# Sixteen drives of a selective scan on one engine, a depthwise convolution by diagonal matrices, and step sizes taken in two slots

## What was changed

All sixteen drives of a tile go to GpSimd; that of slot 0 stands behind the second part of the allocation of slots (its slot 14), that of slot 14 ahead of the first part (its slot 12). The x half of the input projection is computed by itself (two parts of eight matmuls), copied from PSUM to SBUF by ScalarE, and convolved by four diagonal matrices for each group of channels, which VectorE makes at the start in place of the products of weights and taps. The step sizes are taken from PSUM in slots 9 and 10, two channel groups in each, in place of all four in slot 10. A table load for exponentials and logarithms is also asked for in slot 8 of the round ahead of the first tile, and the second tile's tokens come one slot earlier.

```diff
-OWN = (0,)
-HELD = (9, 12, 13)
+HELD = (9, 13, 14)
...
 # GpSimd
-                if s == 1:
+                if s == 0:
                     pool.wait_ge(du_done, i + 1)
...
-                if s == 2:
-                    pool.wait_ge(own_drive, i + 1)
...
-                    if 0 <= g + 2 < STATES * TILES and by_pool(g + 2):
+                    if 0 <= g + 2 < STATES * TILES:
                         drives(g + 2)
...
 # TensorE
+            def project_x(n, b):
+                if b == 0:
+                    pe.wait_ge(h0_done, n + 1)
+                else:
+                    pe.wait_ge(conv_taken, n + 1)
...
+                for c in range(2):
+                    for k in range(KM):
+                        at = 2 * b + c
+                        mm = nc.tensor.matmul(F[:, c * w:(c + 1) * w].rearrange("p (a t) -> p a t", t=TOKENS), inw_x[:, k, at * P:(at + 1) * P],
+                                              h0[n % 3][:, k, 0:images(n), :], start=(k == 0), stop=(k == KM - 1))
+                mm.then_inc(x_d_done, 1)
...
                 for back in range(TAPS):
-                    nc.tensor.matmul(to.rearrange("p (a t) -> p a t", t=TOKENS)[:, :, back:], inw4[:, k, TAPS - 1 - back, c * P:(c + 1) * P],
-                                     h0[n % 3][:, k, 0:images(n), 0:TOKENS - back], start=(k == 0 and back == 0), stop=False,
-                                     skip_group_check=True)
+                    nc.tensor.matmul(to.rearrange("p (a t) -> p a t", t=TOKENS)[:, :, back:], diag_w[:, c, TAPS - 1 - back, :],
+                                     of[:, :, 0:TOKENS - back], start=(back == 0), stop=False, skip_group_check=True)
...
-                if front and s in (4, 5):
-                    convolve(n, 2, s - 4)
+                if front and s == 4:
+                    project_x(n, 1)
+                if front and s == 6:
+                    convolve(n, 2)
...
 # ScalarE
+            def copy_x_d(n, b):
+                act.wait_ge(x_d_done, 2 * n + b + 1)
+                if 2 * n + b > 0:
+                    act.wait_ge(conv_done, KI * n + 2 * b)
+                nc.scalar.activation(x_d[:, 0:2 * width(n)], F[:, 0:2 * width(n)], ACT.Copy).then_inc(x_d_copied, 1)
...
-                if mix and s == 8:
+                if s == 8 and (front or mix):
                     nc.scalar.preload_act_table_set("natural_log_exp_and_others")
-                if front and s == 10:
-                    for c in range(KI):
+                if front and s in (9, 10):
+                    for c in range(2 * (s - 9), 2 * (s - 8)):
                         take_dt(n, c)
...
+                if i + 2 < TILES and s == 14:
+                    copy_x_d(i + 2, 0)
...
 # VectorE
-            def set_up_conv(k):
+            def set_up_taps():
                 dve.wait_ge(conv_in, 16 * len(CONV_LOADS))
-                for a in range(TAPS):
-                    last = nc.vector.tensor_tensor(inw4[:, k, a, :], inw_x[:, k, :], convw[:, a, :], ALU.mult)
+                dve.wait_ge(ident_step, 2)
+                for c in range(KI):
+                    for a in range(TAPS):
+                        last = nc.vector.tensor_scalar(diag_w[:, c, a, :], ident[:], convw[:, c, a:a + 1], None, ALU.mult)
...
-            def drives(g):
-                i = g // STATES
-                dve.wait_ge(b_in[0], 16 * (i + 1))
-                dve.wait_ge(du_done, i + 1)
-                nc.vector.tensor_tensor(cut(drive[g % DRIVES], i), cut(du[i % 2], i),
-                                        b_row[:, 0:1, 0:width(i)].broadcast_to([P, KI, width(i)]), ALU.mult
-                                        ).then_inc(own_drive, 1)
...
-                    if 0 <= g + 1 < STATES * TILES and not by_pool(g + 1):
-                        drives(g + 1)
```

More of the change, by code:

```diff
@@ L131, in build @@
         patches = carve(KF * NP)
-        inw4 = carve(KM * TAPS * DI).rearrange("p (k a d) -> p k a d", k=KM, a=TAPS)
+        inw_x = carve(KM * DI).rearrange("p (k d) -> p k d", k=KM)
+        diag_w = carve(KI * TAPS * P).rearrange("p (c a d) -> p c a d", c=KI, a=TAPS)
+        x_d = carve(2 * N)
         xw = carve(KI * SPLIT).rearrange("p (c a r) -> p c a r", c=KI, a=3)
@@ L144, in build @@
         assert taken[0] <= ARENA
-        inw_x = arena[:, at_drive:at_drive + KM * DI].rearrange("p (k d) -> p k d", k=KM)
-        convw = arena[:, at_drive + 2 * KI * N:at_drive + 2 * KI * N + TAPS * DI].rearrange("p (a d) -> p a d", a=TAPS)
-        at_bias = at_drive + 2 * KI * N + TAPS * DI
+        at_bias = at_drive + 2 * KI * N
         bias, bias_rest = (arena[0:SPLIT, at_bias + q * DI:at_bias + (q + 1) * DI] for q in range(2))
@@ L155, in build @@
         xw_raw = sb("xw_raw", [P, KI, 1 + ROWS])
+        convw = sb("convw", [P, KI, TAPS])
         posb = sb("posb", [P, KM, TOKENS])
@@ L284, in build @@
         aexp_done = sem("aexp_done")
-        inw4_done = sem("inw4_done")
+        taps_done = sem("taps_done")
+        x_d_done = sem("x_d_done")
+        x_d_copied = sem("x_d_copied")
         mixer_setup = sem("mixer_setup")
@@ L310, in build @@
         drive_done = sem("drive_done")
-        own_drive = sem("own_drive")
         scan_done = sem("scan_done")
@@ L383, in build @@
         EMBED_LOADS = [(posb[:], pos), (tokb[:], b_tok), (clsb[:], cls_tok)]
-        CONV_LOADS = [(inw_x, w_in_x), (convw, conv_w.broadcast_to([P, TAPS, DI])),
+        CONV_LOADS = [(inw_x, w_in_x), (convw[:], conv_w),
                       (bias, conv_b.broadcast_to([SPLIT, DI]))]
@@ L394, in build @@
         FILLS = 6
[L396 to L401, removed]
         def scattered_by(t):
@@ L620, in drives @@
                 i, s = divmod(g, STATES)
-                if s == 1:
+                if s == 0:
                     pool.wait_ge(du_done, i + 1)
                 for q in range(2):
-                    if s == max(B_PARTS[q], 1):
+                    if s == B_PARTS[q]:
                         pool.wait_ge(b_in[q], 16 * (i + 1))
-                if s == 2:
-                    pool.wait_ge(own_drive, i + 1)
                 if s == 11 and i >= 1:
@@ L746, in project_patches @@
                 mm.then_inc(tok_done, 1)
-            def convolve(n, c, k):
-                if c == 0 and k == 0:
+            def project_x(n, b):
+                if b == 0:
                     pe.wait_ge(h0_done, n + 1)
-                if n == 0 and c == 0:
[L752 to L756, removed]
-                for back in range(TAPS):
-                    nc.tensor.matmul(to.rearrange("p (a t) -> p a t", t=TOKENS)[:, :, back:], inw4[:, k, TAPS - 1 - back, c * P:(c + 1) * P],
-                                     h0[n % 3][:, k, 0:images(n), 0:TOKENS - back], start=(k == 0 and back == 0), stop=False,
-                                     skip_group_check=True)
[L761 to L766, removed]
@@ new lines, in project_x @@
+                else:
+                    pe.wait_ge(conv_taken, n + 1)
+                if n == 0:
+                    pe.wait_ge(conv_in, 16 * len(CONV_LOADS))
+                w = width(n)
+                for c in range(2):
[3 more added lines that the diff above has]
+                                              h0[n % 3][:, k, 0:images(n), :], start=(k == 0), stop=(k == KM - 1))
@@ new lines, in project_x, with convolve @@
+                mm.then_inc(x_d_done, 1)
+            def convolve(n, c):
+                if c % 2 == 0:
+                    pe.wait_ge(x_d_copied, 2 * n + c // 2 + 1)
+                if n == 0 and c == 0:
+                    pe.wait_ge(taps_done, 1)
+                w, at = width(n), c % 2
+                to = F[:, at * w:(at + 1) * w]
+                of = x_d[:, at * w:(at + 1) * w].rearrange("p (a t) -> p a t", t=TOKENS)
+                for back in range(TAPS):
+                    nc.tensor.matmul(to.rearrange("p (a t) -> p a t", t=TOKENS)[:, :, back:], diag_w[:, c, TAPS - 1 - back, :],
+                                     of[:, :, 0:TOKENS - back], start=(back == 0), stop=False, skip_group_check=True)
+                if n == 0 and c == 0:
+                    pe.wait_ge(bias_split, 4)
+                    pe.wait_ge(one_rows_step, 4)
+                nc.tensor.matmul(to, bias_rows[:, c * P:(c + 1) * P], one_rows[:, 0:w], start=False,
+                                 stop=True, skip_group_check=True).then_inc(conv_done, 1)
@@ L918, in pieces @@
                 if front and s == 0:
-                    for k in range(KM):
-                        convolve(n, 1, k)
+                    convolve(n, 1)
                 if i == TILES - 1 and s == 2:
@@ L934, in pieces @@
                         shared_gate_up(t)
-                if front and s in (7, 8):
-                    convolve(n, 3, s - 7)
+                if front and s == 8:
+                    convolve(n, 3)
                 if back and not mix and s == 8:
                     shared_gate_up(t)
+                if front and s == 9:
+                    project_dt(n)
```

(38 more changed lines are left out.)

## What the kernel has to compute

```python
xz = einsum('btm,im->bti', x, W_in)               # 256 -> 2 x 512
x_d, z = split(xz, 2)
x_d = silu(depthwise_conv(x_d, conv_w, taps=4) + conv_b)
ssm_in = einsum('btd,kd->btk', x_d, W_x)          # dt_raw, 16 of B, 16 of C
delta = softplus(dt_raw * W_dt[:, 0] + b_dt)
A = -exp(A_log)
def step(h, (d_t, b_t, c_t, u_t)):                # over the 37 tokens
    h = exp(d_t * A) * h + d_t * b_t * u_t        # decay, drive
    return h, sum(h * c_t)                        # over the 16 states
y = (ys + D_param * x_d) * silu(z)
h = layernorm(x + y @ W_out.T)
# then: a router takes 8 of 32 experts per token, experts, a shared expert, a layer norm
```

## Where the time went without the edit

| what | value |
|---|---|
| time, median of three runs | 1116.27 us (1110.15 to 1117.84) |
| profiled execution: its own time, its span | 1112.38 us, 1110.6 us |
| busy in the span: PE, DVE, ACT, POOL | 974.4, 844.8, 656.8, 797.4 us |
| busy in 490 to 555 us (65 us): PE, DVE, ACT, POOL | 60.92, 62.20, 41.59, 57.33 us |
| same in 790 to 1110 us (320 us), the experts | 289.70, 153.28, 190.49, 187.50 us |
| scan of slot 0 begins in two neighbouring tiles | at 490.27 and 555.76 us |
| products of weights and taps at the start, DVE | 2.50 us at 11.73, 2.49 us at 14.57 |
| ACT table load at 36.92 us, ahead of the first logarithm | 1.28 us |

### Its profile

One profiled execution on the slowest core, in us unless ns is written; L12 is line 12 of the kernel. 1 busy time (PEld: TensorE's weight loads), 2 busy tenths in 40 slices (PEclk: granted clock), 3 DMA queues, 4 the chain that ended last, 5 costly groups with the idle time before them and its releaser, 6 DMA issues.

```text
span 1110.6 us, 16070 instructions
## 1 busy us (share of the span) xinstructions
PE 974.4 (88%) x4563; PEld 738.9 (67%) x4563; DVE 844.8 (76%) x1579; ACT 656.8 (59%) x1651; POOL 797.4 (72%) x839
## 2 busy tenths in 40 slices
PE   6799899999998998999899987755799999999990
PEld 5677576766667666667676654424588888878880
DVE  4579999999999999999999999974123555555554
ACT  2675766658475675746667475631366666666661
POOL 2335578898989989898898988866303776767675
PEclk8999999999999999999999998986899999999995
DMA  5699421213213131321302121177656888889883
GB/s 191 212 372 381 152 91 31 89 53 93 71 50 115 35 106 47 94 71 51 119 28 89 47 69 67 52 315 260 180 172 194 256 264 258 266 258 285 250 270 108
DMA packets 109782, 169.77 MB, mean 153 GB/s; under 512 B 14511, under 2 KB 93983, under 8 KB 109311
## 3 DMA queue, kind: packets, MB, share of 16 engines
q1 hardware_dynamic: 87487, 107.39, 29.6%
q0 software_dynamic: 16896, 41.80, 12.8%
q10 hardware_dynamic: 5312, 19.55, 5.4%
HBM read 91.72 MB, written 76.98 MB: 152 GB/s over the span
## 4 chain that ended last, share of the span: by engine, by line
PE 34%; DVE 25%; POOL 16%; issue 14%; ACT 5%; DMA 4%; SPq 2%; DVEq 0%; POOLq 0%; ACTq 0%
DVE arena L1402 15%; PE BC L996 11%; POOL arena L636 6%; PE Y L834 5%; POOL pool_dram L614 4%; PE F L758 3%; PE Y L990 3%; PE F L1010 3%; DMA mixer_own<-pool_dram 3%; PE K L1010 3%; DVE arena L1411 3%; PE D L1002 1%; PE K L859 1%; POOL gat L695 1%; ACT D L1127 1%
## 5 line engine op out<-in xcount | busy, mean ns | idle before, releaser
L1402 DVE TENSOR_TENSOR_SCAN arena<-D,arena 128x444 f32<-128x444 f32 (+1 forms) x352 | 350.2, 1036 | 15.9 <-ACT D L1127 10.6
L834 PE MATMUL Y<-arena,ident 128*128 128x444 f32 (+1 forms) x704 | 300.2, 551 | 49.2 <-DVE arena L1411 47.2
L695 POOL DMA_INDIRECT gat<-y_dram,slot_all x176 | 177.4, 1008 | 124.0 <-issue 101.6
L834 PEld LDWEIGHTS Y<-arena,ident 128*128 128x128 f32 x704 | 127.4, 194 | 145.3 <-DVE arena L1411 78.4
L1127 ACT ACTIVATE D<-mixer_own,aneg 128x216 f32<-128x216 f32 (+1 forms) x384 | 148.7, 423 | 122.8 <-DVE arena L1402 120.1
L614 POOL DMA_INDIRECT pool_dram<-hrow,slot_of x176 | 175.1, 995 | 48.1 <-issue 39.0
L636 POOL TENSOR_TENSOR arena<-mixer_own,gat 128x888 f32<-128x888 f32 (+1 forms) x90 | 163.0, 1823 | 37.2 <-DVE arena L1366 12.1
L1127 ACT ACTIVATE D<-arena,aneg 128x216 f32<-128x216 f32 x320 | 127.1, 433 | 104.0 <-DVE arena L1402 103.1
L1411 DVE TENSOR_TENSOR arena<-arena,BC 128x888 f32<-128x888 f32 (+1 forms) x176 | 184.6, 1049 | 4.7
L996 PE MATMUL BC<-arena,xt 128*128 x716 | 185.4, 382 | 0.0
L1647 DVE TENSOR_TENSOR hid<-silu_g,BC 128x128 f32<-128x128 f32 x179 | 51.6, 288 | 163.9 <-ACT silu_g L1263 163.2
(11 more groups left out here) (230 smaller groups left out, 1411.4 us busy)
## 6 DMA issues: line engine op xcount, KB each, us to landing
mixer_own<-pool_dram SPq DMA_DIRECT2D x179, 144.0 KB, 3.7
y_dram<-mixer_own SPq DMA_DIRECT2D x179, 128.0 KB, 2.8
pool_dram<-filler SPq DMA_DIRECT2D x5, 4176.0 KB, 30.3
gat<-b_dram ACTq DMA_DIRECT2D x20, 888.0 KB, 4.6
arena<-in_experts_dram SPq DMA_DIRECT2D x1, 7680.0 KB, 23.4
arena<-in_x_dram SPq DMA_DIRECT2D x10, 648.0 KB, 4.3
pool_dram<-filler SPq DMA_DIRECT2D x1, 4896.0 KB, 34.5
arena<-in_experts_dram SPq DMA_DIRECT2D x1, 4608.0 KB, 15.5
```

The source lines that it names most:

```text
L695: nc.gpsimd.indirect_dma_start(out=gat[0:r, k, b, :], out_offset=None, in_=y_rows[0:(blocks_by(t) - k) * P, :], in_offset=bass.IndirectOff ...
L834: mm = nc.tensor.matmul(Y[j][:, 0:w], ident[:], read[g % 3][:, j * w:(j + 1) * w], start=(s == 0), stop=(s == STATES - 1), skip_group_chec ...
L1402: nc.vector.tensor_tensor_scan(state[g % 2][:, lo:hi], D[b][:, 0:hi - lo], drive[g % DRIVES][:, lo:hi], 0.0, ALU.mult, ALU.add).then_inc(s ...
```

## A guess before measuring

From tile 2 GpSimd's loop was to bound the kernel at about 64.5 us; some 8 us from tiles 2 to 9, 3 in tile 1, 2 in tile 0, 4 at the start, 1 last: 18 us, so 1098 us, 1086 to 1111.

## Measured

Run time went up by 0.52%.

The changed kernel takes 1121.13 us (median of 16 runs, 1118.34 to 1122.57), the kernel before 1115.8 us (16 runs, 1110.15 to 1118.19): a ratio of 1.0052, with an interval of 1.0037 to 1.0067. The profiled execution took 1122.65 us, its span is 1120.9 us; that of before was one of its kernel's faster ones, so the two spans differ by 10.3 us and the medians by 5.3.

What follows compares the result with a forecast made beforehand.

Steps and rivals of the forecast that it cites:

- the slack could take the drive: GpSimd's loop from tile 2: its 2.1 us a tile waiting for router's weights absorbs the sixteenth drive's 1.90 us, leaving 65.2 us.
- the 0.6 and the few tenths expected back: GpSimd's loop: perhaps 0.6 us regained of a 1.63 us scatter, a few tenths from small operations held up beside VectorE's drive.
- VectorE's savings: VectorE's loop from tile 2: its 1.06 us drive, most waits for ScalarE and part of the softplus operation go.
- the waits for ScalarE: VectorE's loop: most of 5.1 and 4.1 us in seven tiles, 1.3 us a tile, should go.
- the softplus operation: On VectorE beside GpSimd's drive of slot 14: falls from 2.51 towards 1.15 us because that drive comes earlier.
- the prediction's figure for VectorE by itself: VectorE's loop from tile 2: with its savings together it could do a tile in about 62 us.
- The eight rounds that were to give 8 us: Tiles 2 to 9: with GpSimd's loop at about 64.5 us they give some 8 us instead of 28.
- the start and the first tiles: Start: 4 us from fewer tap products, a moved table load and earlier tokens; tile 0 gains 2 us, tile 1 about 3.
- Tile 1: Without scatters in tile 1, VectorE's saving holds there: about 3 us.
- The last tile: At the last tile: a gain of 1 us.
- The other side: GpSimd's late drives for slots 0 to 2 around the allocation: loop 0.7 us longer than before, 1122 us; slower 0.05.
- the eight fewer matmuls a tile: On TensorE: the eight fewer matmuls a tile are on no path.

## Afterwards

### Why the prediction was wrong

The prediction was 1098 us, 1086 to 1111; measured were 1121.1 us. It had the right two engines and drew the wrong conclusion from GpSimd's slack.

**The main cause.** The drive of slot 0 on GpSimd, behind the second part of the allocation, lengthens the round of a tile (from one tile's gating product to the next's). Put alone into the kernel before, it took the steady round from 65.49 to 67.21 us and the kernel to 1.0104 of its time; the whole change has the same round, 67.21 us. With that drive back on VectorE and the rest of the change kept, rounds took 65.81 us on average and the kernel 1112.0 us, 0.9981 of the kernel before.

**The step that failed: the slack could take the drive.** The prediction read that GpSimd waited 2.1 us a tile for the router's weights, set the drive's 1.90 us against it, and got a loop of 65.2 us, with other gains 64.5. But that wait lies ahead of the weights and the drive behind them. GpSimd starts on the weights' signal and reaches the drive of slot 0 27.7 us later; VectorE starts on that drive and reaches the next weights without a break. Work put between the signal and the drive lengthens the circle; the idle time at the other end doesn't shrink, as it is VectorE's part of the circle that it waits for. The trace shows it: 15.5 us of this wait in seven rounds after, 15.0 before. In four kernels with the drive of slot 0 on GpSimd the leg, from its first drive behind the weights to that of slot 0, was 26.92 to 27.71 us, and the round less this leg 39.59 to 39.60 us. The sum of GpSimd's work was forecast well: its busy time rose from 57.6 to 58.6 us a round (means of three rounds), 1.0 us, as the drive's 1.90 us less the 0.6 and the few tenths expected back. The place of the work was the error, and the round grew by 1.72.

**A misread row helped it.** The scan taken as that of slot 0 (555.76 us) was slot 1's; slot 0's begins at 551.42 us. GpSimd's first drive of the tile ended at 551.85 + 1.90 = 553.75 us in the same place of the old list, 2.3 us after the scan of slot 0 that would use a drive put there. Read rightly, that row gives the wait nearly as it came: 2.49 us were measured.

**A second wait that the prediction had no term for: GpSimd's product.** VectorE's savings were there: its own drive is gone, the waits for ScalarE too, the softplus operation takes 1.12 us in place of 2.51. VectorE's busy time fell from 62.7 to 60.4 us a round, and the round of 67.31 us less its two waits for GpSimd is 62.0 us, the prediction's figure for VectorE by itself. But the last sum of the softplus waits 2.84 us for a product that GpSimd makes, which comes at the same distance from the router's weights as before (549.65 less 527.79 is 21.9 us, 545.21 less 523.45 was 21.8), and the scan of slot 0 waits 2.49 us. Before, VectorE already came to that sum only 0.1 us after the product had ended:

```profile
523.28 0.17 DVE L1506 RECIPROCAL winv<-wsum 111x2 f32<-111x2 f32 x1
...
545.32 1.14 DVE L1377 SCALAR_TENSOR_TENSOR mixer_own<-arena,ln_small 128x888 f32<-128x888 f32 x1
...
551.42 2.05 DVE L1402 TENSOR_TENSOR_SCAN arena<-D,arena 128x444 f32<-128x444 f32 x2
```

```profile
543.14 2.07 POOL L643 TENSOR_TENSOR arena<-arena 128x888 f32<-128x888 f32 x1
```

So what VectorE saves ahead of that sum, on the waits for ScalarE and on the slow softplus operation, can't shorten the round: with the drive of slot 0 back on VectorE and these savings kept, the sum waited 2.83 us and the rounds were no shorter than before. The eight rounds that were to give 8 us cost 13.3 between the two profiled executions.

**Right in size, wrong in reason: the softplus operation.** It fell as forecast, but not because the drive of slot 14 moved. With that drive back behind the first part of the allocation the operation still took 1.12 us, since VectorE, rid of its waits for ScalarE, now comes to it first. The move itself cost 0.8 us a round: with it undone the round was 66.42 us and the kernel took 1114.6 us, 1.0012 of the kernel before. The prediction had counted it as a pure gain.

**Too high: the start and the first tiles.** 4 us at the start and 2 in tile 0 were forecast, 4.1 together were measured. Tile 1 was to gain 3 us and gained 0.25, as its next scan of slot 0 waits 2.15 us for GpSimd too; that it has no scatters doesn't help. The last tile gained 0.1 us, not 1. No run took the start's parts one by one.

**The other side was named and under-priced.** The prediction's way to a slower kernel was late drives around the allocation, with a loop 0.7 us longer and 1122 us. The loop got 1.72 us longer, and the start's 4.1 us made up for part of it. That its time lies so near the 1121.1 us measured is chance.

**Right:** the eight fewer matmuls a tile are on no path. TensorE's busy time fell from 60.8 to 58.5 us a round (means of three), and the kernel before with the drive of slot 0 moved alone, which has them all, has the same round of 67.21 us. (The new projection's two parts are four matmul calls each, which the trace shows as eight records; with sixteen calls of the convolution that makes 24 a tile in place of 32.)

### What to carry to other kernels

When two engines wait for each other once a round, slack is worth something only where it lies: before moving work, draw the circle (signal, work, signal, work) and ask on which leg the work lands, not how idle the engine is in sum. Then compare the start of the consumer that will read the moved result with the end of the producer's present work at that place; one such pair of rows decides more than busy shares. And after a saving on one engine, look for the next thing it waits for: here GpSimd's product ended 0.1 us before VectorE came to it, so that almost nothing saved ahead of it could count.

### What was not expected of the hardware

In the changed kernel an operation of 128x32 on GpSimd (L561) took 1.02 us where it took 0.22 in another run. It ran from 541.02 to 542.04 us, beside VectorE's softplus operation of 540.84 to 541.96 us, which reads two tensors from SBUF. With the drive of slot 14 back behind the allocation's first part it came at 535.00 us, ahead of the softplus operation, and took 0.22. With one scatter moved ahead of the router's weights another such operation (L563, from 537.01 to 538.15 us) took 1.14 us in place of 0.29, again beside the softplus (536.88 us, 1.12 us long). In both the held-up operation ended 0.08 to 0.15 us after VectorE's. The Trainium skill, "SBUF — State Buffer", section "Who interferes with whom", says that a VectorE instruction with two SBUF inputs contends with a GpSimd instruction that reads SBUF, and its section "Summary: rules for kernel authors" that the one to issue second is blocked until the first has ended; the trace agrees, with these numbers. The same rule bears on the softplus operation in the kernel before: 2.51 us from 537.90 us, begun while a GpSimd drive ran from 537.54 to 539.46 us, against 1.12 us without one. So a tiny operation on a critical leg can cost as much as the large one beside it.
